# The last head's outputs, statistics and logits, split into two halves of the tokens

**Trace summary.** One profiled execution on the slowest core, in us unless ns is written; L12 is line 12 of the kernel. 1 busy time (PEld: TensorE's weight loads), 2 busy tenths in 40 slices (PEclk: granted clock), 3 DMA queues, 4 the chain that ended last, 5 costly groups with the idle time before them and its releaser, 6 DMA issues. The chain is left out here.

```text
span 1200.3 us, 15854 instructions
## 1 busy us (share of the span) xinstructions
PE 1118.4 (93%) x5551; PEld 892.0 (74%) x5551; DVE 938.3 (78%) x1250; ACT 646.6 (54%) x833; POOL 830.7 (69%) x839
## 2 busy tenths in 40 slices
PE   4979999999999998989999999999999988779996
PEld 3868888888888887778888888888877767344443
DVE  7668888885888997767988888778977678877773
ACT  3366666655666667654665666556666655311110
POOL 3398887786788896577888888757987556135552
PEclk9989999999999999999999999999999999889999
DMA  5020100000001000000200001000000206768871
GB/s 193 18 81 26 27 18 21 25 27 27 19 18 36 9 28 18 18 19 27 96 19 26 18 21 33 27 19 18 27 19 18 80 9 265 318 219 300 311 283 38
DMA packets 31150, 84.63 MB, mean 71 GB/s; under 512 B 6871, under 2 KB 7383, under 8 KB 26848
## 3 DMA queue, kind: packets, MB, share of 16 engines
q1 hardware_dynamic: 22704, 66.76, 16.3%
q0 software_dynamic: 7168, 12.60, 3.1%
q10 hardware_dynamic: 1200, 4.26, 0.9%
HBM read 79.40 MB, written 16.78 MB: 80 GB/s over the span
## 5 line engine op out<-in xcount | busy, mean ns | idle before, releaser
L1353 POOL TENSOR_TENSOR psums<-psums,probs 128x512 f32<-128x512 f32 (+3 forms) x256 | 264.5, 1033 | 76.6 <-ACT probs L759 62.1
L756 ACT ACTIVATE probs<-probs 128x1024 f32<-128x1024 f32 (+1 forms) x160 | 155.9, 975 | 180.8 <-DVE probs L988 180.1
L994 DVE TENSOR_TENSOR p_lo<-probs,p_hi 128x1024 fp32r<-128x1024 f32 (+1 forms) x160 | 192.1, 1201 | 25.1 <-ACT p_hi L769 24.5
L1035 DVE SCALAR_TENSOR_TENSOR acc<-work,rinv,acc 128x512 f32<-128x512 f32 x248 | 179.7, 745 | 32.5 <-PE work L489 31.9
L769 ACT ACTIVATE p_hi<-probs 128x1024 fp32r<-128x1024 f32 (+1 forms) x160 | 155.1, 969 | 71.1 <-POOL probs L1343 52.1
L759 ACT ACTIVATE probs<-probs 128x1024 f32<-128x1024 f32 (+1 forms) x160 | 156.1, 976 | 5.1
L487 PE MATMUL work<-xt_hi,w_hi 128*128 128x512 f32 x320 | 130.0, 406 | 8.4 <-DVE xt_lo L1016 5.5
L487 PE MATMUL ctx_ps<-p_hi,v_hi 128*128 128x512 f32 (+3 forms) x384 | 131.5, 342 | 6.6 <-DVE p_lo L994 6.3
L487 PE MATMUL score_ps<-q_hi,k_hi 128*128 128x512 f32 (+3 forms) x384 | 133.6, 348 | 0.3 <-POOL k_lo L1331 0.3
L488 PE MATMUL score_ps<-q_lo,k_hi 128*128 128x512 f32 (+3 forms) x384 | 133.6, 348 | 0.0
L489 PE MATMUL score_ps<-q_hi,k_lo 128*128 128x512 f32 (+3 forms) x384 | 133.5, 348 | 0.0
(11 more groups left out here) (148 smaller groups left out, 2405.7 us busy)
## 6 DMA issues: line engine op xcount, KB each, us to landing
mask<-masks_dram SPq DMA_DIRECT2D x32, 1024.0 KB, 8.4
w_in<-w_dram SPq DMA_DIRECT2D x45, 256.0 KB, 2.6
wo_in<-wo_dram SPq DMA_DIRECT2D x32, 256.0 KB, 2.7
rows_scratch<-acc SPq DMA_DIRECT2D x2, 2048.0 KB, 8.4
rows_scratch<-late_rows ACTq DMA_DIRECT2D x2, 2048.0 KB, 15.7
acc<-x_dram SPq DMA_DIRECT2D x8, 256.0 KB, 5.1
acc<-x_dram SPq DMA_DIRECT2D x1, 2048.0 KB, 8.5
weight_t<-weight_dram SPq DMA_DIRECT2D x1, 1024.0 KB, 5.0
```

Source lines behind the costliest of these rows:

```text
L756: f(probs[:, s, 0:w_], probs[:, s, 0:w_], ACT.Tanh, scale=1.0 / (TANH_CAP * DH ** 0.5)).then_inc(tanhed, 1)
L994: v.tensor_tensor(p_lo[:, s, 0:w_], probs[:, c % P_SLOTS, 0:w_], p_hi[:, s, 0:w_].bitcast(F32), ALU.subtract).then_inc(p_split_lo, 1)
L1035: v.scalar_tensor_tensor(out=to, in0=work[:, i % 2, :], scalar=rinv[:, t:t + 1], in1=tile, op0=ALU.mult, op1=ALU.add).then_inc(bank_read, 1)
L1353: p.tensor_tensor(sums, sums, a, ALU.add).then_inc(p_added, 1)
```

**Starting point.**

| | before |
|---|---|
| median of 3 runs | 1204.9 us (1204.01 to 1206.78) |
| the profiled execution's own time | 1202.11 us |
| its span in the profile | 1200.3 us |
| granted TensorE clock, mean of the span | 0.979 |
| TensorE matmuls busy | 1118.4 us (93%) |
| VectorE busy | 938.3 us (78%) |
| ScalarE busy | 646.6 us (54%) |
| GpSimd busy | 830.7 us (69%) |

**Task.**

```
x = x + attention(layernorm(x))   # x: (2, 1024, 512), 16 query heads, 4 key/value heads, head size 128
#   scores = 30 tanh((q k^T + alibi) / sqrt(128) / 30), causal softmax, ctx @ Wo + bo
z = layernorm(x)
logits = z @ router_w.T           # 32 experts, router_w: (32, 512)
expert, weight = argmax(logits), max(softmax(logits))
w_scaled = clip(round(W / 0.5), -1, 1) * scale[:, None]
x = x + weight * (z @ (w_scaled * mask[expert]).T)   # mask: (32, 512, 512)
```

**Modification.** The last head has its own order of steps. Its softmax sums are split in two jobs ("fin" 0 and 1), and its projected tiles are jobs "last" 0 to 7; fin 0 and tiles 0 to 3 stand ahead of the last two products with v. VectorE adds those tiles and takes the statistics of 0 to 2 around the low part of the last unit. Tiles 4 to 7 are interleaved with the turns of 0 to 3. In that head the previous head's projected tiles 4 and 5 move ahead of the last unit's scores, and tiles 0 and 1 ahead of the first unit's product with v. The last head's output weights have buffers of their own and are split under its unit 3, their low part on GpSimd instead of VectorE. Two of VectorE's operations on the experts' weight move behind the choice of experts for tiles 0 to 3, the third behind the last step on the places. The rows of tiles 0 to 3 and those weights take room that held masks, so of the masks (128x2048, 1 MB each) loaded ahead of the last stage, 4, 2 and 7 instead of 7, 2 and 4 belong to the three stages of loading.

```diff
     if h == HEADS:
-        return ([("pv", u - LAG) for u in range(LAG)] + [("sum", 0)] + [("out", t) for t in range(NT)])
+        return ([("pv", u - LAG) for u in range(LAG)] + [("fin", 1), ("last", 4), ("last", 5), ("r2", NT), ("last", 6),
+                ("r2", NT + 1), ("last", 7), ("r2", NT + 2), ("r2", NT + 3), ("lg", 2)])
     more = h < HEADS - 1
...
     x = [EXTRA.get((h, i), []) for i in range(9)]
+    if h == HEADS - 1:
+        return (s[0] + c[0] + s[1] + c[1] + x[2] + s[2] + total + o[0] + o[1] + c[2] + x[3] + s[3] + o[2] + o[3] + c[3]
+                + o[4] + o[5] + s[4] + o[6] + c[4] + o[7] + [("fin", 0)] + [("last", t) for t in range(4)])
     if v:
...
 PRELUDE = ([(-1, "q", 0), (-1, "k", 0), (-1, "q", 1), (-1, "k", 1)] + [(-1, "v", j) for j in range(NT // 2)])
-TAIL = ([(HEADS, "r2", t) for t in range(NT, NT + 4)] + [(HEADS, "lg", 2), (HEADS, "r2", NT + 4), (HEADS, "lt", 2)]
+TAIL = ([(HEADS, "r2", NT + 4), (HEADS, "lt", 2)]
         + [(HEADS, "r2", t) for t in range(NT + 5, TILES)]
...
            (HEADS, "mt", 2)])
-BANKED = ("q", "k", "v", "sum", "out", "ln", "r2", "lg", "lt", "rk")
+BANKED = ("q", "k", "v", "sum", "out", "fin", "last", "ln", "r2", "lg", "lt", "rk")
 BY_ACT = ("r2", "lg")
...
+        wo_last_hi = at(e0 + 6 * 8192, "wo_last_hi", [P, D], F32R)
+        wo_last_lo = at(e0 + 6 * 8192 + 2048, "wo_last_lo", [P, D], F32R)
         weight_t = at(e1, "weight_t", [P, DC * D])
...
         place[0] = e2
-        late_rows = sb("late_rows", [P, NT, ROW])
+        place[0] += 4 * ROW * 4
+        late_rows = [at(e0 + 4 * 8192, "late_rows0", [P, 4, ROW]), sb("late_rows1", [P, 4, ROW])]
         late_logits_t = sb("late_logits_t", [E, 512])
...
         second = base + NT * D * 4
-        free = [[e0 + 8192 * i for i in range(7)], [base, base + 8192], [after, after + 8192, second, second + 8192],
-                [e1 + 8192] + [e2 + 8192 * i for i in range(4)]]
+        free = [[e0 + 8192 * i for i in range(4)], [base, base + 8192],
+                [after, after + 8192, second, second + 8192, e0 + 6 * 8192, e2, e2 + 8192],
+                [e1 + 8192, e0 + 4 * 8192, e0 + 5 * 8192, e2 + 2 * 8192, e2 + 3 * 8192]]
         assert e0 + 7 * 8192 <= e1
...
             load_masks(len(free[1]))
-            sp.wait_ge(bank_filled, JOB[(HEADS, "out", 0)] + 1)
+            sp.wait_ge(bank_filled, JOB[LAST[4]] + 1)
             sp.dma_start(scale_t[:, :], scale).then_inc(scale_in, 16)
-            sp.wait_ge(bank_read, EMPTIED[JOB[(HEADS, "out", NT - 1)]])
+            sp.wait_ge(bank_read, EMPTIED[JOB[LAST[NT - 1]]])
             load_masks(len(free[2]))
...
                 last.then_inc(pv_done, 1)
-            def sum_probs(i, h):
-                pe.wait_ge(p_added, (h + 1) * ADDS)
+            def sum_probs(i, h, tiles=range(NT)):
+                pe.wait_ge(p_added, (h + 1) * ADDS if NT - 1 in tiles else h * ADDS + 4)
                 dst = bank(i)
-                for t in range(NT):
+                for t in tiles:
                     last = mm(dst[:, t:t + 1], psums[:, h % 2, t * P:(t + 1) * P], ones[:, :], start=True, stop=True)
...
             def project_out(i, h, t):
...
                     pe.wait_ge(ctx_split_lo, 2 * h + t // 4 + 1)
-                if t == 0 and h < HEADS - 1:
+                if t == 0:
                     pe.wait_ge(wo_split_lo, h + 1)
-                elif t == 0:
-                    pe.wait_ge(wo_split_last, 1)
                 dst = bank(i)
                 q = slice(t * P, (t + 1) * P)
-                product(dst, (ctx_hi[:, q], ctx_lo[:, q]), (wo_hi[:, :], wo_lo[:, :])).then_inc(bank_filled, 1)
+                hi, lo = (wo_last_hi, wo_last_lo) if h == HEADS - 1 else (wo_hi, wo_lo)
+                product(dst, (ctx_hi[:, q], ctx_lo[:, q]), (hi[:, :], lo[:, :])).then_inc(bank_filled, 1)
             def turned(t):
...
             def split_wo(h):
                 act.wait_ge(wo_landed, 16 * (h + 1))
-                if h:
+                last = h == HEADS - 1
+                if last:
+                    act.wait_ge(bank_filled, w_done(NW - 1))
+                elif h:
                     act.wait_ge(bank_filled, JOB[(h, "out", NT - 1)] + 1)
-                f(wo_hi[:, :], wo_in[:, :], ACT.Copy).then_inc(wo_split_hi, 1)
+                f((wo_last_hi if last else wo_hi)[:, :], wo_in[:, :], ACT.Copy).then_inc(wo_split_hi, 1)
             def split_rope(job):
...
                             split_wo(h - 1)
+                        if n == 3 and h == HEADS - 1:
+                            split_wo(h)
                         for job in ropes[n]:
...
             split(HEADS * NU - 1)
-            split_wo(HEADS - 1)
-            work_through(HEADS, steps(HEADS))
-            tail = {job[1:]: JOB[job] for job in TAIL if job in JOB}
+            split_ctx(HEADS * NU - 1)
+            tail = {job[1:]: JOB[job] for job in JOBS if job[0] == HEADS}
             act.wait_ge(ln_step, STEPS_3[0])
...
                 if a < 4:
-                    norm(late_rows[:, a, 0:D], late_rows[:, a, D:ROW], 3, a, l2_normed)
+                    norm(late_rows[a // 4][:, a % 4, 0:D], late_rows[a // 4][:, a % 4, D:ROW], 3, a, l2_normed)
                 if a:
...
             act.wait_ge(l2_normed, NT + 4)
-            nc.scalar.dma_start(table[:, NT:NT + 4, :], late_rows[:, 0:4, :]).then_inc(late_stored, 16)
+            nc.scalar.dma_start(table[:, NT:NT + 4, :], late_rows[0][:, :, :]).then_inc(late_stored, 16)
             act.wait_ge(ln_step, STEPS_3[1])
             for a in (4, 6):
-                norm(late_rows[:, a, 0:D], late_rows[:, a, D:ROW], 3, a, l2_normed)
+                norm(late_rows[a // 4][:, a % 4, 0:D], late_rows[a // 4][:, a % 4, D:ROW], 3, a, l2_normed)
             act.wait_ge(l2_normed, NT + 6)
             act.wait_ge(l2_normed_dve, 2)
-            nc.scalar.dma_start(table[:, NT + 4:TILES, :], late_rows[:, 4:NT, :]).then_inc(late_stored, 16)
+            nc.scalar.dma_start(table[:, NT + 4:TILES, :], late_rows[1][:, :, :]).then_inc(late_stored, 16)
             keep_logits(2)
...
                 v.reciprocal(rinv[:, :], work[:, i % 2, 0:NT]).then_inc(bank_read, 1)
+            def invert_last(half):
+                i, tiles = JOB[FIN[half]], slice(4 * half, 4 * half + 4)
+                dve.wait_ge(bank_filled, i + 1)
+                v.reciprocal(rinv[:, tiles], work[:, i % 2, tiles]).then_inc(bank_read, 1)
+            def add_last(t):
+                i = JOB[LAST[t]]
+                dve.wait_ge(bank_filled, i + 1)
+                dve.wait_ge(bank_read, EMPTIED[JOB[FIN[t // 4]]])
+                dve.wait_ge(bank_read, EMPTIED[JOB[(HEADS - 1, "out", t)]])
+                v.scalar_tensor_tensor(out=late_rows[t // 4][:, t % 4, D:ROW], in0=work[:, i % 2, :],
+                                       scalar=rinv[:, t:t + 1], in1=acc[:, NT + t, :], op0=ALU.mult, op1=ALU.add
+                                       ).then_inc(bank_read, 1)
             def add_out(h, t):
...
             split(HEADS * NU - 1)
-            dve.wait_ge(wo_split_hi, HEADS)
-            v.tensor_tensor(wo_lo[:, :], wo_in[:, :], wo_hi[:, :].bitcast(F32), ALU.subtract).then_inc(wo_split_last, 1)
-            work_through(HEADS, steps(HEADS)[:LAG + 1])
             def apply_mask(e):
...
             def late_stats(t):
-                dve.wait_ge(bank_read, EMPTIED[JOB[(HEADS, "out", t)]])
-                tile_stats(late_rows[:, t, D:ROW], t)
-            for t in range(NT):
-                add_out(HEADS, t)
-                if t == 5:
-                    scales(3, slice(0, 4), 5)
-                    assert done[0] == STEPS_3[0], done
-                if t and t != 5:
-                    late_stats(t - 1)
-                if t == 4:
-                    variances(3, slice(0, 4))
+                dve.wait_ge(bank_read, EMPTIED[JOB[LAST[t]]])
+                tile_stats(late_rows[t // 4][:, t % 4, D:ROW], t)
+            for t in range(3):
+                late_stats(t)
+            split_ctx(HEADS * NU - 1)
+            late_stats(3)
+            variances(3, slice(0, 4))
+            invert_last(1)
+            add_last(4)
+            scales(3, slice(0, 4), 5)
+            assert done[0] == STEPS_3[0], done
             late_stats(4)
-            late_stats(NT - 1)
+            for t in range(5, NT):
+                add_last(t)
+                late_stats(t)
             variances(3, slice(4, NT))
...
             for t in (5, 7):
-                norm(late_rows[:, t, 0:D], late_rows[:, t, D:ROW], 3, t, l2_normed_dve)
+                norm(late_rows[1][:, t % 4, 0:D], late_rows[1][:, t % 4, D:ROW], 3, t, l2_normed_dve)
+            keep_logits((HEADS, "lt", 2), 0)
+            pick(1, (HEADS, "lt", 2), 0, 4, 1)
             dve.wait_ge(weight_in, 16)
...
             v.tensor_scalar(weight_t[:, :], weight_t[:, :], -1.0, ROUND, ALU.max, ALU.add).then_inc(weight_step, 1)
-            dve.wait_ge(weight_step, 2)
-            dve.wait_ge(scale_in, 16)
```

(39 more changed lines are left out.)

**Effect.** Change in run time: +0.87%.

The kernel got slower: 1215.3 us (median of 4 runs, 1214.59 to 1217.07) against 1204.45 us (4 runs, 1202.58 to 1206.78), a ratio of 1.0087 with a 95% interval of 1.0067 to 1.0107. The profiled execution took 1214.59 us, its span is 1212.8 us.

What follows compares the result with a forecast made beforehand. It took a serial chain on one core ahead of the experts, paced by VectorE, as the bound; 3 us gained, about 2 given back by the late store: 1204.9 - 1.3 = 1203.6 us, range 1199.5 to 1207.0 us.

Steps and rivals of the forecast that it cites:

- The gather also waits for the late stores, and the second of them becomes the last releaser: Ahead of the first gather: the late rows' second store lands at 1053 us or later and becomes the last releaser.
- The store gives back about 2 of the 3 us: Before the gather: the second store, sharing DMA engines with 7 MB of masks, takes back about 2 of 3 us gained.
- a slack of at most 4 us: Second late store before the change: issued after the second scales at 1037.0 us, landing at 1053 or later.
- 2 us earlier: Second half's scales in the last head: they gain some 2 us on 1036.86 us.
- The strongest way to the slower side: Seven masks hold the second store back 5 us and stretch the 5.04 us first gather by 2: 1207.6 us; slower: 0.20.
- The low part of the last unit comes 3 to 4 us later: VectorE, last head: four adds, a reciprocal and reordered outputs put it 3 to 4 us behind 1016.48 us.
- The first scales and logits move forward by 3 us, the places to 1054: After the last unit: first scales at 1027.5 instead of 1030.6 us, logits 3 us earlier, places about 1054 instead of 1057.18.
- The stage behind the gather is left alone: Steady matmul stage after the gather: unchanged, so only an earlier first gather can shorten the time.

**Why the prediction was wrong.**

The prediction said 1203.6 us, in a range from 1199.5 to 1207.0 us; measured were 1215.3 us, against 1204.45 before the change.

**The main cause** is that three more masks, 3.1 MB, were put in front of the late rows' stores. After the change seven masks went to the DMA engines at 1037.87 us, 0.8 us ahead of the first store and 4.9 us ahead of the second; 11.5 MB took the engines at 392 to 424 GB/s until 1067 us, and the second store landed 26.56 us after its issue. The places had been known 11.2 us earlier, at 1058.08 us, and the gather, which needs the whole table, waited.

Two runs put a price on the three masks. The kernel before with nothing but its masks' loads split 4, 2, 7 instead of 7, 2, 4 took 1211.62 us beside 1205.37, 6.3 us more, its store 25.65 us. The changed kernel without the transfers of three of the seven masks took 1210.27 us beside 1205.71, so 4.6 of the loss of 10.9 us stayed and 6.3 us went. In the profiles the three masks make 7.2 and 7.4 of the 10.3 us by which the last stage's first product came later. (Such times are counted from the last instruction that both orders share, VectorE's count of the experts' tokens, at 1002.63 us after the change and 1000.73 before.)

The other 2.9 us of the 10.3 come with the new order of the last head. With four masks, as before the change, the store still landed 4.8 us later than before, as the masks went out 3.2 us and the second store 2.2 us later. With the transfers of all seven masks left out the store landed ahead of the places, and the profiled execution, from the last common instruction on, took as long as the kernel before, 199.6 us instead of 210.2 (its whole time was 1205.51 us, and the median of the kernel before beside it 1205.71). The ten runs of that kernel have a median 3.1 us above before; where these come from stays open. They go with a lower mean clock: eight of the ten runs had 0.970 to 0.974, where the fifteen of the kernel before beside them had 0.973 to 0.980. One profile of the changed order at such a clock (0.969), with the seven masks issued behind the stores, had its places 4.9 us later than after the change, with the places' own products at a granted clock of 0.59 instead of 1.00; that this is what happened in the ten runs is not shown.

The Trainium skill, DMA: Bandwidth & Descriptors, in Queues, rings and completion order, says that each DMA engine takes turns between the queues that have work for it. The trace agrees: from 1046 to 1062 us the masks' queue moved 606 packets and the stores' queue 605. The masks' packets are larger, so the stores got 2.41 of 6.78 MB, 151 of 424 GB/s, and landed only after all seven masks. The landings follow the masks' number: 23.7 us in the median beside seven of them, 18.3 beside four, 7.2 alone (15.7 beside four before the change, where the masks had gone out 3.3 us ahead of the first store instead of 0.8).

The steps of the prediction, one by one:

- *The gather also waits for the late stores, and the second of them becomes the last releaser.* Right: it is the longest link of the chain after the change.
- *The store gives back about 2 of the 3 us.* This is the step that failed, by the size of a term: the time for which three more masks hold the second store back. The prediction names no price for it; with a slack of at most 4 us, as it has it, 2 us given back mean less than 5 us. The masks' bytes alone are 7.4 us at 424 GB/s, and they cost 7.2 us of landing in the changed kernel (19.38 us with three left out, 26.56 with them) and 8.9 us in the kernel before (16.8 and 25.65). The slack was misread too: it was reckoned with the median of both stores, 15.7 us, from the end of the scales, but the second store was issued only at 1038.60 us and took 16.8 us, which leaves 1.8 us. And the store's start went the other way: the second half's scales came 2.2 us later, not 2 us earlier. Together the store landed 12.0 us later than before, against those 1.8 us.
- *The strongest way to the slower side: the masks hold the store back by 5 us and stretch the first gather by 2, 1207.6 us.* The right mechanism, too small: 7.2 to 8.9 us instead of 5. The gather was not stretched, 5.22 against 5.04 us. The prediction doesn't add up the 1207.6 us, and its own range ended below it, at 1207.0.
- *The low part of the last unit comes 3 to 4 us later.* It came 6.2 us later. Four adds ahead of it were counted, and outputs that delay the last unit's scores; the previous head's output ahead of the first unit's product with v was not. TensorE waited 1.15 us for VectorE's reciprocal, ran that output at a granted clock of 0.50, and the product started 2.8 us late. With that output put back alone, the low part came 2.2 us earlier.
- *The first scales and logits move forward by 3 us, the places to 1054.* This failed as well: the scales came 0.3 us later and the logits began 0.8 us later. What was moved ahead of the last unit delayed it by 6.2 us and saved 5.9 us between it and the scales. The places gained 1.0 us all the same, as the logits ran in 3.62 instead of 5.74 us at a granted clock of 1.00. That is not the new order's doing as far as the runs show: the kernel before with only its masks moved ran them in 3.62 us too. With the one output put back, the scales came 1.9 us and the places 2.6 us earlier than before the change, so in that profiled execution most of the forecast gain was there; the late store hid it, and the kernel took 1215.02 us.
- *The stage behind the gather is left alone.* Right: 134.7 us from the first product to the end, 134.3 before.

**What to carry to other kernels.**

Memory that a reorder takes from prefetched buffers is paid for in the transfers' time: list what shares the DMA engines with the one store or load that releases the next stage, sum the bytes, and divide by the rate the trace shows when they are full. Look at the size of their packets too: here the store's, about half as large as the prefetch's, got 36% of the bytes while both ran. A prefetch put back behind that transfer isn't free either, as it then meets the transfers of the next stage. And work moved ahead of the last serial unit pays only by what it saves behind that unit less what it delays it; here 5.9 us less 6.2, and 2.2 of the delay came from a single output moved one place too far.

**What the hardware showed.**

- Two queues that shared the DMA engines got the same number of packets in 16 us, 606 and 605, and not the same bytes, 4.35 and 2.41 MB.
- The DMA engines moved 421 to 425 GB/s in the four windows of 5 us from 1045 to 1065 us after the change, loads and stores mixed. With three masks held back into the last stage, one gather there took 17.20 us to land, where the median of that run is 8.6 us.
- GpSimd's first issue of an indirect DMA took 3.21 us with the seven masks' transfers left out, and 3.24 us with them behind the stores, instead of 1.25 us, each time while VectorE ran a 2.30 us operation with two inputs in SBUF. The Trainium skill, SBUF — State Buffer, in SBUF: two separate sides, says that such an operation and a GpSimd operation that reads SBUF hold a shared pair of ports against each other, so that the one that starts second waits for the first to end. The traces agree: the issue, which reads its row numbers from SBUF, began 0.20 and 0.17 us after VectorE's operation and was 1.96 and 1.99 us longer.
